# A fused convolution and gated linear kernel: new order of the opening, narrow first filter products, early last products

**Profile.** The page is one execution under the profiler, slowest core; times in us unless marked ns, Lnnn a source line. Parts: engine busy times, 40 slices in busy tenths (PEclk is TensorE's granted clock), DMA queues, the critical chain, the costliest instruction groups (busy, mean ns, idle before and its releaser), DMA issues.

```text
span 340.5 us, 8185 instructions
## 1 busy us (share of the span) xinstructions
PE 304.0 (89%) x2872; PEld 232.0 (68%) x2872; DVE 222.4 (65%) x789; ACT 161.9 (48%) x323; POOL 3.7 (1%) x20
## 2 busy tenths in 40 slices
PE   0024998779999999999999999999999999999995
PEld 0013975746868696868777786869686877868663
DVE  6876999988666757576666666675867475543232
ACT  3959997486354444628282644445372422201000
POOL 4000000000000000000000000000000000000000
PEclk9999999999999999999999999999999999999999
DMA  7926929039756757392928375564839273913011
GB/s 258 412 93 231 334 71 340 10 126 318 242 203 184 257 167 277 105 330 77 324 73 278 136 246 194 190 249 151 290 91 347 70 264 120 329 42 125 0 64 62
DMA packets 33282, 65.39 MB, mean 192 GB/s; under 512 B 7402, under 2 KB 9706, under 8 KB 33260
## 3 DMA queue, kind: packets, MB, share of 16 engines
q1 hardware_dynamic: 33260, 65.10, 55.0%
HBM read 55.55 MB, written 8.68 MB: 189 GB/s over the span
## 4 chain that ended last, share of the span: by engine, by line
PE 79%; DVE 10%; DMA 5%; ACT 3%; issue 2%; SPq 0%; DVEq 0%
PE lin L557 49%; PE conv L533 24%; PE lin L577 4%; DMA toep<-kernels 3%; DMA kernels<-k_parts 1%; ACT damp L387 1%; DVE kern L780 1%; DVE x_lo L830 1%; DVE y L652 1%; PE k_sums L507 1%; DVE res L652 1%; DMA rate<-rates 1%; DMA swapped<-wave 1%; ACT w_lo L414 1%; PE z_turned L567 1%
## 5 line engine op out<-in xcount | busy, mean ns | idle before, releaser
L557 PE MATMUL lin<-w_hi,y_hi 128*128 128x364 f16 x384 | 121.8, 317 | 0.1
L557 PE MATMUL lin<-w_hi,y_lo 128*128 128x364 f16 x384 | 121.7, 317 | 0.0
L557 PE MATMUL lin<-w_lo,y_hi 128*128 128x364 f16 x384 | 121.5, 316 | 0.0
L533 PE MATMUL conv<-x_hi,toep 128*128 128x256 f16 (+7 forms) x1024 | 103.2, 228 | 5.4 <-DMA toep<-kernels 4.4
L533 PE MATMUL conv<-x_lo,toep 128*128 128x256 f16 (+7 forms) x512 | 95.8, 227 | 0.0
L533 PEld LDWEIGHTS conv<-x_hi,toep 128*128 128x128 f16 x1024 | 79.9, 98 | 10.1 <-issue 4.3
L426 ACT ACTIVATE y_hi<-y 128x1024 f16<-128x1024 f32 x16 | 16.9, 1057 | 75.8 <-DVE y L652 75.8
L557 PEld LDWEIGHTS lin<-w_hi,y_lo 128*128 128x128 f16 x384 | 37.2, 97 | 22.1
L652 DVE SCALAR_TENSOR_TENSOR y<-conv,y_scale,mask 128x256 f32<-128x256 f32 x64 | 27.8, 479 | 36.7 <-PE conv L533 36.7
L557 PEld LDWEIGHTS lin<-w_hi,y_hi 128*128 128x128 f16 x384 | 37.3, 97 | 20.5 <-issue 0.4
L557 PEld LDWEIGHTS lin<-w_lo,y_hi 128*128 128x128 f16 x384 | 37.4, 97 | 20.1
(11 more groups left out here) (153 smaller groups left out, 269.9 us busy)
## 6 DMA issues: line engine op xcount, KB each, us to landing
toep<-kernels SPq DMA_DIRECT2D x32, 1024.0 KB, 7.9
xc<-x_cols SPq DMA_DIRECT2D x16, 512.0 KB, 3.8
res<-x_rows SPq DMA_DIRECT2D x16, 512.0 KB, 9.7
out<-res SPq DMA_DIRECT2D x15, 512.0 KB, 2.8
w_raw<-weights SPq DMA_DIRECT2D x4, 1092.0 KB, 8.2
kernels<-k_parts SPq DMA_DIRECT2D x64, 4.0 KB, 1.4
swapped<-wave SPq DMA_DIRECT2D x26, 32.0 KB, 2.3
b_raw<-lora_b SPq DMA_DIRECT2D x1, 512.0 KB, 13.8
```

Source lines behind the costliest of these rows:

```text
L533: mm = pe.matmul(conv[h // 2][:, h % 2, d:BLOCKS], toep[:, u, h, part, d * P:(d + 1) * P], x[:, u, h, 0:n], start=(d == 0 and part == 0 an ...
L557: mm = pe.matmul(lin[c][:, 0:CH], first[:, u, k], second[:, k, c * CH:(c + 1) * CH], start=(k == 0 and first is y_hi and second is w_hi), ...
```

**Starting point.**

| what | before |
|---|---|
| median of three runs (lowest to highest) | 343.29 us (342.83 to 343.71) |
| the profiled execution | 342.32 us |
| span of its profile | 340.5 us |
| TensorE busy (products) | 304.0 us, 89% |
| VectorE busy | 222.4 us, 65% |
| ScalarE busy | 161.9 us, 48% |
| DMA moved | 65.39 MB, mean 192 GB/s |
| chain that ended last | PE 79%, DVE 10%, DMA 5%, ACT 3%, issue 2% |

**Computes.**

```python
# x: (32 batch, 64 features, 1024 positions), length: (32,)
P = dtA[:, :, None] * arange(1024)                 # dtA = A * dt, complex, 64 waves per feature
Cs = Cc * (exp(dtA) - 1.0) / A
K = 2.0 * einsum('hn,hnl->hl', Cs, exp(P)).real    # one filter per feature
...
y = irfft(rfft(x * mask, 2048) * rfft(K, 2048))[..., :1024]
y = (y + x * mask * D[:, None]) * mask
out = y @ W.T + b                                  # W: 1024 x 1024
scores = softmax(y @ gate_w.T + gate_b)
lora = [y @ A[:r].T @ B[:, :r].T for r in (8, 16, 32, 64)]
return x + out + lora[argmax(scores)]              # the weight of a top-1 choice is 1
```

**Modification.** The opening's orders on ScalarE, VectorE and TensorE are set anew: the damp factors of the second filter go behind sine and cosine, the first filter is taken before the second one's ramp product, and the weights' squares, sums and scale go later. The first two filters (g < 2) are summed in four products of 32 columns, each into its own 32 rows, so that one operation scales all rows; the skip term sits in column 0 of a wide, otherwise zero tile and is added by the scaling itself, for all filters. Eight products of ones into a free bank (`warm_up`) stand before the first convolution. In the last tile the products of two column groups of the low-rank term move in between the last group's linear products, behind its sixth block of eight. The stores of the filters stay where they were, in SyncE's queue. In the repeated steps `square_x` moves from a step's start to the end of the step before.

```diff
 KROW = P + LENGTH
+WARM_UP = 8
 HALF = RMAX
 LAST = 96
+LAST_K = 5

...
     return not isinstance(n, int) or 0 <= n < below
+
+
+def kern_steps(g):
+
+    return 2 * g if isinstance(g, int) and g < 2 else 5 * g - 6

...
         skip_q = sb("skip_q", [P, TILES])
+        skip_wide = sb("skip_wide", [P, TILES, STEP])
         ones = sb("ones", [P, P], BF16)
...
             damp_waves(0, 0)
-            damp_waves(1, 1)
             act.wait_ge(turns_set, 1)
...
             turn_waves(0)
+            damp_waves(1, 1)
+            damp_waves(2, 0)
             square_w(0)
+            turn_waves(1)
+            split_x(0, 0)
             square_w(2)
-            turn_waves(1)
             square_w(4)
-            split_x(0, 0)
+            square_x(1, 1)
+            turn_waves(2)
             square_w(6)
-            square_x(1, 1)
-            damp_waves(2, 0)
-            turn_waves(2)
             split_x(1, 1)
...
             split_y(1, 1)
+            square_x(3, 1)
             damp_waves(4, 0)
...
             def step(t, u):
-                if known(t + 1, TILES):
-                    square_x(t + 1, 1 - u)
                 if known(t + 3, TILES):
...
                     turn_waves(t + 3)
+                if known(t + 2, TILES):
+                    square_x(t + 2, u)

...
                     pe.wait_ge(y_scale_set, 4 * g - 3)
-                pe.matmul(k_sums[:, 0:P], mode[:], wave[:, r, 0], start=True, stop=True).then_inc(k_summed, 1)
+                if isinstance(g, int) and g < 2:
+                    for h in range(HT):
+                        mm = pe.matmul(k_sums[STEP * h:STEP * (h + 1), 0:STEP], mode[:, h], wave[:, r, 0, h],
+                                       start=True, stop=True, tile_position=(0, STEP * h))
+                else:
+                    mm = pe.matmul(k_sums[:, 0:P], mode[:], wave[:, r, 0], start=True, stop=True)
+                mm.then_inc(k_summed, 1)

...
                     sum_squares(1, 1)
+                if (t, h) == (0, 2):
+                    swap_waves(2, 0)
+                if (t, h) == (0, 3):
                     sum_weights()
-                if (t, h) == (0, 3):
-                    swap_waves(2, 0)
                 if (t, h) == (1, 1):
...

-            def multiply_z(t):
+            def multiply_z(t, groups=(2, 0, 1)):
                 if isinstance(t, int) and t == 0:
...
                 pe.wait_ge(z_high_set, t + 1)
-                for c in (2, 0, 1):
+                for c in groups:
                     w = Z0 if c == 2 else CH
...
                         sum_reach(2)
-                    if k == 5:
                         sum_squares(2, 0)
...
                         multiply(t, u, c, k)
+                        if isinstance(t, int) and (t, c, k) == (TILES - 1, 1, LAST_K):
+                            multiply_z(t, (2, 0))
                     if c == 0:
...
                         turn_z(t)
-                multiply_z(t)
+                multiply_z(t, (1,) if isinstance(t, int) and t == TILES - 1 else (2, 0, 1))

...
                 pe.matmul(k_reach_sum, ones[:], k_reach[:], start=True, stop=True).then_inc(k_reach_done, 1)
+
+            def warm_up(n):
+                for _ in range(n):
+                    pe.matmul(lin[0][:], ones[:], bc(ones[:], 1, [P, 4, P]), start=True, stop=True)

...
             sum_waves(1, 1)
+            warm_up(WARM_UP)
             convolve(0, 0)
...
             link(dve.memset(quarter_all[:], 0.25 * TURN))
+            link(dve.memset(skip_wide[:], 0.0))

...
                 dve.wait_ge(k_summed, g + 1)
-                for j in range(HT):
-                    rows = slice(STEP * j, STEP * (j + 1))
-                    dve.tensor_scalar(kern[rows], k_sum[rows, j], k_scale[rows, group(g)], None, ALU.mult)\
+                if isinstance(g, int) and g < 2:
+                    stt(kern[:], k_sums[:, 0:STEP], k_scale[:, group(g)], skip_wide[:, g], ALU.mult, ALU.add)\
                         .then_inc(kern_chain, 1)
-                dve.wait_ge(kern_chain, 6 * g + 4)
-                tt(kern[:, 0:1], kern[:, 0:1], skip_q[:, group(g)], ALU.add).then_inc(kern_chain, 1)
-                dve.wait_ge(kern_chain, 6 * g + 5)
+                else:
+                    for j in range(HT):
+                        rows = slice(STEP * j, STEP * (j + 1))
+                        skipped = skip_wide[rows, group(g)].rearrange("p g c -> p (g c)")
+                        stt(kern[rows], k_sum[rows, j], k_scale[rows, group(g)], skipped, ALU.mult, ALU.add)\
+                            .then_inc(kern_chain, 1)
                 if later(g, 1):
...
                         dve.wait_ge(k_out[p], 32 * g)
+                dve.wait_ge(kern_chain, kern_steps(g + 1) - 1)
                 dve.tensor_copy(k_parts[:, 0], kern[:]).then_inc(kern_chain, 1)
-                dve.wait_ge(kern_chain, 6 * g + 6)
+                dve.wait_ge(kern_chain, kern_steps(g + 1))
                 tt(k_parts[:, 1], kern[:], k_parts[:, 0], ALU.subtract).then_inc(k_split, 1)
...
                 tt(b_low[0:HALF], b_raw[0:HALF], b_hi[0:HALF].bitcast(F32), ALU.subtract).then_inc(b_low_set, 1)
+
+            def split_bias():
                 dve.wait_ge(bias_hi_set, 1)
...
             dve.wait_ge(skip_in, 16 * HT)
-            link(tt(skip_q[:], skip_q[:], k_scale[:], ALU.mult))
+            link(tt(skip_wide[:, :, 0], skip_q[:], k_scale[:], ALU.mult))
+            settle()
+            take_kernels(0)
             multiply_ramp(1)
-            settle()
-            take_kernels(0)
             wrap_phases(1)
...
             set_mask()
-            sum_w()
-            scale_x(1, 1)
-            scale_w()
-            unscale_y(0)
-            scale_y(1)
-            unscale_y(1)
             finish_waves(2, 0)
...
                 if n == 0:
+                    if later(t, 1):
+                        dve.wait_ge(y_lo_set, t)
+                else:
                     if later(t, 2):
...
                         .then_inc(unscale_set, 1)
-                    if later(t, 1):
-                        dve.wait_ge(y_lo_set, t)
                 dve.wait_ge(conv_done, 2 * t + n + 1)
...

+            scale_x(1, 1)
+            sum_w()
+            weigh_re(2, 0)
             take_y(0, 0, 0)
+            weigh_im(2)
+            weigh_sum(2)
             split_x(1, 1)
-            weigh_waves(2, 0)
+            scale_w()
+            unscale_y(0)
+            scale_y(1)
+            unscale_y(1)
             take_y(0, 0, 1)
             split_w(0)
+            take_kernels(2)
+            split_w(1)
             split_y(0, 0)
-            split_w(1)
-            take_kernels(2)
             for k in range(2, 5):
...
             unscale_y(2)
+            split_b()
             pick_rank(0, 0)
             weigh_waves(3, 1)
-            split_b()
+            split_bias()
             split_z(0)
...
```

More of the change, by code:

```diff
@@ L921, in _ @@
             dve.wait_ge(skip_in, 16 * HT)
-            link(tt(skip_q[:], skip_q[:], k_scale[:], ALU.mult))
-            multiply_ramp(1)
+            link(tt(skip_wide[:, :, 0], skip_q[:], k_scale[:], ALU.mult))
             settle()
             take_kernels(0)
+            multiply_ramp(1)
             wrap_phases(1)
```

**Outcome.** Faster: a run takes 0.63% less time than it did.

The changed kernel took 340.55 us (median of 14 runs, 339.86 to 343.21), the kernel before 343.1 us (14 runs beside them, 342.22 to 344.73). The ratio over all runs is 0.9937, 95% interval 0.9916 to 0.9957 (the two medians alone would give 0.9926): faster by about 0.6%, or 2.2 to 2.5 us. The profiled execution took 340.62 us with a span of 338.8 us.

A forecast was written before the change was run, and what follows sets the result against it. With TensorE full from 80 to 325 us, only the opening, bound by VectorE's order after the first stage, and the tail could move the end; 3.6 + 0.6, about 4.2 us of 343.29, gave 339.1 us, 8 in 10 between 336.9 and 341.6.

The forecast's parts named there:

- the steady part can't change: From 80 to 325 us: TensorE is busy 244.88 of 245 us and nothing in the diff lessens its products there.
- VectorE's order bounds the opening behind the first stage: From 60 to 70 us: TensorE idle 3.81 us while VectorE is busy 8.98 us, so VectorE's order bounds the opening.
- the first filter gains 3.0 us: First filter's chain in the opening: loses damp factors, ramp product and separate scalings, 1.2 + 0.8 + 1.0 = 3.0 us.
- some 3.4 us earlier: Second filter's transfer, which ended the opening's last wait at 42.81 us: expected to come some 3.4 us earlier.
- the opening's term of 3.6 us: Opening's part of the forecast gain: 3.6 us in the sum 3.6 + 0.6.
- At like length: Second filter's transfer in the opening: expected to take about as long as before, when it took 9.60 us.
- last wait: Opening's last wait, ended by the second filter's transfer at 42.81 us before; expected some 3.4 us earlier.
- The tail's 0.5 to 0.8 us: Tail: one of two evictions in a row (1.03 us) runs under the last products, giving 0.5 to 0.8 us.
- the eight products of ones ahead of the first convolution fall into a wait: Opening on TensorE: the eight extra products were expected inside a wait; no size of their own given.
- The way to the other side: Opening: weights' split comes late, first linear tile stalls between blocks for over 4 us, time 344.8 us; slower: 0.06.

**Why the prediction was right in its direction and 1.4 us too low.**

The main cause of the measured gain is an earlier first convolution. The first filter is split 3.0 us earlier (18.54 and not 21.52 us), the first convolution starts 1.8 us earlier (28.08 and not 29.87 us), and VectorE, which after it works almost without a break, is done with the fourth filter's reach (the sum that sets the scale of y, for which TensorE waits) 1.9 us earlier (68.33 and not 70.26 us); TensorE is full from there on, so this reaches the end. The last tile adds a smaller part. With only the last tile's change put into the kernel before, it took 342.31 us against 343.3, and the whole change 340.55 us: by these medians about 1.8 us from the opening and 1.0 from the tail, though the ratios of the same runs would divide the gain into 0.9 and 1.2 us. The traces are clearer. Compared at like clock, the opening gives 2.0 us at the fourth convolution: 84.70 against 82.68 us where the clock fell behind 68 us in both, 83.70 against 81.72 us where it did so in neither (the latter with ten products of ones put into the wait there).

- That the steady part can't change was right: TensorE is busy 244.88 of 245 us in both. That VectorE's order bounds the opening behind the first stage was right as well: TensorE's wait of 2.5 us for the fourth filter's reach stands in both kernels.
- That the first filter gains 3.0 us was right up to its split: one damp group, the ramp product behind it and the single scaling gave 21.52 to 18.54 us, 1.3 us of it ahead of the denominator (13.49 to 12.20 us) and 1.7 us behind.
- The step that failed is the second filter's transfer, expected "some 3.4 us earlier", and with it the opening's term of 3.6 us, which measured about 2.0 us. The second split was 3.7 us earlier, but the last half of its transfer landed only 1.8 us earlier (for the product at 41.10 and not 42.86 us). "At like length" was right for the transfer itself, 9.6 us for its slower half in both. What the forecast left out is the store ahead of it, which it moved as though it took its time wherever it stands. The first store, issued 3.0 us earlier, stood behind the opening's loads and took 3.15 us to the next issue and not 1.86. With 0.5 MB of the loads moved behind, the first convolution started at 26.83 us, 3.0 us earlier than before, all that the forecast had counted for it. The second store was held up beside the first transfer and took 6.21 us and not 4.26. From the first transfer's issue to the second's it is 9.1 to 9.3 us in all seven profiled executions with both stores in SyncE's queue, whether the second store was issued 3.0 or 5.0 us behind the first transfer. So the second transfer gained what the first one gained, and the earlier second split gave nothing of its own.
- The transfer was also not the only last wait to follow. In the changed kernel's profiled execution it is off the chain, since the first convolution's first 24 products took 3.04 us, about twice what they took at full speed (1.68 us), and VectorE's work behind it came last. In the execution with ten products of ones put into the later wait, whose opening is the same, those 24 took 1.68 us; there VectorE waited 2.45 us for the third filter's product, which TensorE runs behind the second transfer, and was done with the fourth filter's reach at 68.29 us, no sooner than 68.33. So the two bounds lie close together, and which one ends last differs from one execution to the next. With the loads moved alone VectorE idled 3.4 us for that product, came only 0.2 us earlier to the fourth filter, and the kernel took 339.5 us; with the product also put ahead of the second convolution the idle time went and it took 336.99 us. An earlier first filter alone soon meets the second bound.
- The tail's 0.5 to 0.8 us was about right: 0.4 to 0.7 us in the traces; run alone, 1.0 us by the medians, with an interval from 0.6 to 1.8 us.
- That the eight products of ones ahead of the first convolution fall into a wait was right. Without them the kernel took 340.76 us.
- The way to the other side, a late split of the weights, happened in part: their scale came 1.8 us later (36.29 and not 34.49 us). The first linear tile did not stall for it; TensorE was busy 5.00 of 5.00 us from 50 to 55 us, as before.
- Not foreseen was the clock. In the changed kernel's profiled execution the granted clock was 0.50 of full speed, 1.2 and not 2.4 GHz, from 69 to 72 us, after a wait of 2.5 us, and 48 linear products took 9.16 and not 7.41 us. The Trainium skill (TensorE: Matmul & The Clock Gate, section HAM oscillation — how this bites in real kernels) states that a wait for data between matmul stretches can drop the clock; the traces agree, with the 9.16 us above. Ten products of ones in that wait kept the clock up and brought the fourth convolution 0.96 us forward. The fall is not the change's own: the kernel before, with only its tail changed, fell in the same way in its profiled execution. But it bears on the comparison. A mean granted clock of 0.997 or more shows in 7 of 17 executions of the kernel before and in none of 14 of the changed kernel (0.989 to 0.995), so the clock may have taken back a part of the gain; with the ten products, five of six executions had 1.000 and the median was 339.92 us.

Open is how the opening's gain divides among the reorderings, the narrow products and the single scaling: none was run alone. The traces show only that the split of the first filter has the reorderings and the single scaling in its path. The narrow products took 0.33 us where one wide product took 0.79, but they ended at 17.39 us, 0.46 us ahead of the scaling that reads them (17.85 us), so their own length was hardly waited for; what they give is that one scaling can take all rows.

**What to carry to other kernels.**

An earlier store or load is worth its shift only if its surroundings allow it: look at what the DMA engines carry at the new time, and take the time to landing from there, not from the old place. When a chain is shortened, ask which second chain lies just behind it, and what small product of that chain sits in an engine's fixed order behind a large wait; moving that one product was worth 2.5 us here. A forecast for the opening is best made at the last point before the steady part, where all chains meet again, here the fourth convolution.

**What the runs showed of the hardware that was not expected.**

- A store of four 4 KB pieces took 1.86 to 6.21 us from issue until the next transfer could be issued, by what else was in flight. Beside a transfer of 2 MB it gained nothing by being issued 2 us sooner (9.30 and 9.23 us from that transfer's issue to the next one's); issuing it from another engine's queue changed the landing of what depends on it by 0.7 us.
- The clock's falls differ from one execution to the next. Of 17 executions of the kernel before, the seven with a mean granted clock of 0.997 or more took 342.18 to 342.8 us, the ten with 0.99 to 0.994 took 343.19 to 344.53 us. The changed kernel's 14 executions do not sort in this way: one with 0.989 took 340.47 us, one with 0.995 took 341.25 us.
- Eight products of 512 columns, 3.6 us of work, ended 1.3 us ahead of the first convolution of the changed kernel, and its first 24 products still took 3.04 us, as they did without the eight. After a gap of 0.97 us, in another execution of the same opening, the 24 took 1.68 us, and so they did after a gap of 0.46 us with the loads moved behind. The granted clock's column reads 1.00 in the slow stretch (26 to 30 us) as in the fast one with the loads moved (26 to 28 us), so that slow start has to be read from the products' own durations.
